# Block one's expert weights in two loads and two stores per piece, each behind a step of the recurrence, and the last loads of expert weights without their in-flight limit

## The chip, the cores and the metric

The kernel runs as one program on the 8 cores of one Trainium2 chip. Each core works alone; no data passes between cores. Two cores share one batch of the input. The metric is the device time of the slowest core, in microseconds. Three timed runs of the kernel before gave a median of 1134.62 us (1132.9 to 1135.37).

## The reference

The reference is a chain of four small blocks over x, 4 batches of 512 tokens of width 256, with a condition vector of 256 per batch. The kernel computes, per batch:

- block 0: a low-rank linear map made from the condition (two factors of rank 8 from a two-layer network), then a mixture of 8 experts (width 64, top 2) on each token;
- block 1: an LSTM over the 512 tokens with hidden width 256, then a mixture of 10 experts on its output (2 shared, 8 routed with top 2), each an RMS norm, a 256 by 1024 product, a gelu and a 1024 by 256 product;
- block 2: a recurrent cell without history (one tanh layer), then 8 experts with a 256 by 256 product each (top 2);
- block 3: two low-rank maps from the condition, then a shared and 8 routed gated networks with layer norm (top 1), applied to selected tokens.

Each block's condition part feeds its expert part, and the result is added to x. The LSTM is the only part in which a token waits for the token before it (here with its experts; the gated sum over the top 2 is left out):

```python
def step(carry, xp_t):
    prev_h, prev_c = carry
    h_bar = xp_t + prev_h @ Wh
    i = jax.nn.sigmoid(h_bar[:, 0:Hdim])
    f = jax.nn.sigmoid(h_bar[:, Hdim:2 * Hdim])
    o = jax.nn.sigmoid(h_bar[:, 2 * Hdim:3 * Hdim])
    g = jnp.tanh(h_bar[:, 3 * Hdim:4 * Hdim])
    next_c = f * prev_c + i * g
    next_h = o * jnp.tanh(next_c)
    return ((next_h, next_c), next_h)
_, hs = jax.lax.scan(step, (h0, c0), xs)
...
xn = _rmsnorm(x, g)
h = jnp.einsum('btc,ech->bteh', xn, W1) + b1
h = jax.nn.gelu(h, approximate=False)
return jnp.einsum('bteh,ehc->btec', h, W2) + b2
```

## The kernel before

A core runs the LSTM of its batch over all 512 tokens and the experts for half of them. Every fp32 weight is split into two fp16 numbers, a high and a low part, and each product is three fp16 matmuls.

**The start** (to about 58 us) loads the factors and the resident weights and prepares the first 32 tokens.

**The recurrence** is `step(t)` on each engine, 512 times. TensorE adds the gate products into the banks LGA, LGB and LGO, VectorE reduces them (L1100), ScalarE takes the tanh (L851, L853, L856), and VectorE writes the new state H (L1113 to L1119), which the next step's matmuls read. The semaphore `l_pre[2]` counts the steps whose last matmul is done. Other work stands in the slots between the steps, in an order that is fixed when the kernel is built.

**Steps 0 to 226** are the list OPENING. Each of its 227 entries is a slot: a stage of block 0 for tile 1, 2 or 3 (128 tokens each), and at most one item of other work. The items are ("late", k), ("misc", k), ("set", k), ("row", k) and ("mat", k). A set item is one of 144 pieces in which the streamed weights of the experts are split: ScalarE makes the high part and a scaled copy for GpSimd (L839, L844), VectorE the low part of most columns, and GpSimd that of 240 columns (`set_low`, L758) one item later. There are 48 units of three pieces. SyncE loads a unit (512 KB, L604) into one of three raw buffers and stores the result of an earlier unit (512 KB, L622) to the DRAM tensor split_weights. A row item is a pair of small fp32 matmuls (`factor_column`, L1610) on factors of block 3 that SyncE loads in halves (256 KB, L612).

GpSimd also makes the residual rows that the core owns, once for each of three windows of tokens (`own_rows`): DMAs copy them within SBUF, and when they have landed two multiplies and one add run. `own_rows(0)` stands where tile 1 ends, in slot 47. ScalarE may be two set pieces ahead of GpSimd and no more (`act.wait_ge(p_low, at - 1)`).

**After step 230** the experts run in three chunks of tokens: 115, 78 and 63 rows of the core. Chunks 0 and 1 are spread over the steps that follow. Chunk 2 starts when step 511 is done and has no steps beside it. Each chunk needs all 12 sets of expert weights: 10 for block 1 and one each for blocks 2 and 3. A set has two halves (first product, second product), and `half_set` on SyncE loads a half in four transfers of 256 KB (L680) from split_weights. Six places hold sets, and in the last chunk three more that the recurrence has left (its inputs XP, its weights in WH and WL, and the resident weights). `free` waits until the earlier user of a place is done. `since` gives the step from which a transfer may be issued, or None where no step releases it: that is so for the last ten halves, sets 7 to 11 of chunk 2, which are issued after step 511. A list in_flight holds two transfers (AFLOAT), and before the next one is issued SyncE waits for the older of them:

```python
if len(in_flight) == AFLOAT:
    landed, count = in_flight.pop(0)
    if begin is None or begin + k < T:
        sp.wait_ge(landed, count)
```

Of the kernel before, what the change touches and what calls it, by code (L numbers as in the profile page):

```python
# [240 lines left out]
def opening_plan():  # L241
# [15 lines left out]
    while tiles or other:  # L257
# [3 lines left out]
        if tiles and (due or not other or tiles[0] in light):  # L261
            t = tiles.pop(0)
            done += t not in light
            slots.append((t, other.pop(0) if t in light and other else []))
        else:
            slots.append((None, other.pop(0)))
    return slots


OPENING = opening_plan()  # L270


# [108 lines left out]
def adaln_lstm_moe(nc, a, out, split):  # L381
    with ExitStack() as ctx:
# [203 lines left out]
        def _(sp):  # L586
# [18 lines left out]

            def load_row(h):
# [7 lines left out]
            def store(i):  # L614
# [5 lines left out]
                dst, src = (w.rearrange("p (v c) -> p v c", v=2)[:, :, u % 2 * RU:(u % 2 + 1) * RU]  # L620
                            for w in (split[SPLIT[n], u // 2], EW[u // 2][n % SPLIT_NB][:, :]))
                sp.dma_start(dst, src).then_inc(split_out[n % SPLIT_NB], 16)  # L622

            rows = list(range(2 * (NPAIR - 1) * FUNITS))
            for what, i in RING:
# [9 lines left out]
                elif what == "set":  # L635
                    n, u = divmod(i, UPS)
                    load(what, i, a["stream"][SPLIT[n], :, u * RU:(u + 1) * RU], RU)
# [17 lines left out]
            for i in range(SPLIT_NB):  # L655
                sp.wait_ge(split_out[i], 16 * UPS * (NEW // SPLIT_NB))
# [60 lines left out]
        def _(g):  # L717
# [17 lines left out]
            copied = [0]  # L735

            def own_rows(q):
                lo, n = WINDOWS[q][0], OWN[q]
                g.wait_ge(r_row, rows_done(("tile", (WINDOWS[q][1] - 1) // P), 1))
                for half, dst in enumerate((RW[q], RXO[q])):  # L740
                    at, end = lo + half * n, lo + (half + 1) * n
                    while at < end:
                        to = min(end, (at // P + 1) * P)
                        o = at - lo - half * n
                        g.dma_start(dst[o:o + to - at, :], RXL[at // P][at % P:at % P + to - at, :]).then_inc(both_in, 16)
                        copied[0] += 1
                        at = to
                g.wait_ge(both_in, 16 * copied[0])
                G.tensor_scalar(RXO[q][0:n, :], RXO[q][0:n, :], col("half", 1, 1)[0:n, :], None, ALU.mult).then_inc(own_sum, 1)
                G.tensor_scalar(RW[q][0:n, :], RW[q][0:n, :], col("half", 1, 0)[0:n, :], None, ALU.mult).then_inc(own_sum, 1)  # L750
                g.wait_ge(own_sum, 2 * q + 2)
                G.tensor_tensor(RW[q][0:n, :], RW[q][0:n, :], RXO[q][0:n, :], ALU.add).then_inc(own_row, 1)

# [1459 lines left out]
```

## Time and profile before

| | us, or number |
|---|---|
| median of three timed runs | 1134.62 |
| profiled execution, its own time | 1136.64 |
| its span, slowest core (core 7) | 1134.8 |
| spans of the eight cores | 1123.4 to 1134.8 |
| matmuls and weight loads of TensorE, core 7 | 23,202 and 23,202 |
| first gate tanh of step 0, core 7 | 58.6 |
| first gate tanh of step 511, core 7 | 1028.3 |

In the page, TensorE is busy 87% of the span, VectorE 76%, ScalarE 55%, GpSimd 11%, and the DMA engines move 127 GB/s on the mean. A busy share says little here, since the recurrence keeps three engines passing work to each other. A step is read as the time between two first gate activations (ScalarE, L851, TG<-LGA). The span has three stretches: the start (58 us), 512 steps (970 us, of which OPENING has the first 227), and the last chunk (106 us). In the page's words, SPq is SyncE's queue; q1 are the transfers that SyncE issues, q0 those of GpSimd, and q8 and q14 are transfers of instructions to the engines. "issue" is time in which an engine waited for nothing that the profile names.

### The profile page before, as it was taken

To read this page: it belongs to the slowest core of one execution; us is meant where nothing else is said; L and a number is where in the kernel's file an instruction comes from. 1 tells how busy PE (TensorE), PEld (TensorE's weight loads), DVE (VectorE), ACT (ScalarE), POOL (GpSimd) and SP (SyncE) were. 2 spreads that over 40 slices of the span, in tenths; PEclk is the share of its full clock that TensorE was granted. 3 is DMA by queue.
4 is the path that set the end of the run, shared out by engine and by line. 5 is a ranking of instruction groups with operands and counts; after the bars stand their busy time and mean duration, and the time that the engine had idled before them with its cause. 6 is when DMAs were issued, how large, how long until landed. Compare 5 with 4: busy or idle time off the path is not lost.

```text
span 1134.8 us, 60082 instructions; the slowest of 8 cores (1123.4 to 1134.8 us)
## 1 busy us (share of the span) xinstructions
PE 992.1 (87%) x23202; PEld 874.6 (77%) x23202; DVE 867.6 (76%) x8001; ACT 624.3 (55%) x3370; POOL 125.8 (11%) x186
## 2 busy tenths in 40 slices
PE   6598978899998998889999999988999999898646
PEld 2277867788888887778999898877898888777634
DVE  1588878788888888878888888888788878885425
ACT  1344766677677786845666553433566643334700
POOL 1000232223133232240000000000000000000000
PEclk9555555555555555558999999988899999976966
DMA  8502345565366565434454444201144444543440
GB/s 264 166 3 64 96 141 157 154 176 155 117 184 182 177 185 154 123 96 135 134 143 134 126 146 138 78 31 50 41 125 134 133 124 149 138 155 117 138 125 3
DMA packets 100877, 144.41 MB, mean 127 GB/s; under 512 B 7746, under 2 KB 72930, under 8 KB 100589
## 3 DMA queue, kind: packets, MB, share of 16 engines
q1 hardware_dynamic: 100109, 139.64, 42.3%
q8 instruction: 182, 2.98, 1.1%
q14 instruction: 106, 0.87, 0.3%
q0 software_dynamic: 480, 0.92, 0.3%
HBM read 114.58 MB, written 25.43 MB: 123 GB/s over the span
## 4 chain that ended last, share of the span: by engine, by line
PE 55%; DVE 17%; issue 13%; ACT 10%; DMA 2%; POOL 1%; SPq 1%; DVEq 1%; POOLq 0%
PE LGA L1650 11%; PE LGB L1650 6%; PE LGB L1660 6%; PE LGA L1660 6%; DVE H L1113 5%; PE AP L1610 5%; PE LGO L1650 4%; PE DP L1747 4%; DVE LGO L1100 4%; PE LGO L1660 4%; ACT TOG L853 4%; ACT TC L856 4%; PE DP L1583 2%; PE AP L1747 2%; DMA EW<-in_resident 1%
## 5 line engine op out<-in xcount | busy, mean ns | idle before, releaser
L851 ACT ACTIVATE TG<-LGA 128x3 f32<-128x3 f32 x512 | 88.7, 173 | 358.5 <-DVE LGA L1100 355.5
L1650 PE MATMUL LGA<-H,WL 128*128 128x16 f16 (+1 forms) x3072 | 204.3, 175 | 37.7 <-DVE H L1113 12.8
L1113 DVE SCALAR_TENSOR_TENSOR H<-TOG,TC 128x1 f16<-128x1 f32 x1024 | 154.4, 159 | 78.2 <-ACT TC L856 22.3
L1650 PEld LDWEIGHTS LGA<-H,WL 128*128 128x128 f16 x3072 | 155.8, 101 | 73.1 <-DVE H L1113 58.5
L1650 PE MATMUL LGB<-H,WL 128*128 128x16 f16 (+1 forms) x3072 | 198.3, 173 | 1.8 <-issue 1.8
L1660 PE MATMUL LGB<-H,WH 128*128 128x2 f16 (+1 forms) x3072 | 190.2, 171 | 0.3 <-issue 0.3
L856 ACT ACTIVATE TC<-DC 128x1 f32<-128x1 f32 x1024 | 164.8, 201 | 7.2 <-DVE WORK L1105 0.9
L1660 PE MATMUL LGA<-H,WH 128*128 128x2 f16 (+1 forms) x3072 | 164.0, 171 | 0.0
L1650 PEld LDWEIGHTS LGB<-H,WL 128*128 128x128 f16 x3072 | 157.0, 100 | 2.1 <-issue 2.1
L1660 PEld LDWEIGHTS LGB<-H,WH 128*128 128x128 f16 x3072 | 155.2, 100 | 0.4 <-issue 0.4
L1115 DVE SCALAR_TENSOR_TENSOR HT<-TOG,TC 128x1 f32<-128x1 f32 x1024 | 149.5, 152 | 1.5 <-issue 1.2
L1105 DVE SCALAR_TENSOR_TENSOR WORK<-TG 128x2 f32<-128x2 f32 x1024 | 140.9, 159 | 11.7 <-ACT TG L851 5.3
L758 POOL TENSOR_TENSOR EW<-GL,EW 128x240 f16<-128x240 f32 x144 | 103.7, 721 | 371.7 <-DVE H L1119 371.7
L1119 DVE TENSOR_TENSOR H<-HT,H 128x1 f16<-128x1 f32 x1024 | 142.2, 158 | 0.6
L1650 PE MATMUL LGO<-H,WL 128*128 128x16 f16 (+1 forms) x2048 | 129.6, 173 | 3.5 <-issue 3.4
L1660 PEld LDWEIGHTS LGA<-H,WH 128*128 128x128 f16 x3072 | 131.3, 100 | 0.7
L1660 PE MATMUL LGO<-H,WH 128*128 128x2 f16 (+1 forms) x2048 | 124.3, 170 | 1.3 <-issue 1.3
L1100 DVE TENSOR_REDUCE LGA<-LGA 128x3 f32<-128x6 f32 x512 | 86.8, 169 | 44.0 <-PE LGA L1660 29.5
L1670 PE MATMUL LGA<-XP,IDH 128*128 128x6 f16 x512 | 93.9, 183 | 21.0 <-ACT TG L851 10.1
L1100 DVE TENSOR_REDUCE LGO<-LGO 128x2 f32<-128x4 f32 x512 | 86.6, 169 | 22.7 <-PE LGO L1660 6.0
L853 ACT ACTIVATE TOG<-LGO 128x2 f32<-128x2 f32 x512 | 88.1, 172 | 21.6 <-DVE LGO L1100 6.0
L1670 PEld LDWEIGHTS LGA<-XP,IDH 128*128 128x128 f16 x512 | 67.5, 132 | 36.8 <-ACT TG L851 30.2
(317 smaller groups left out, 2859.1 us busy)
## 6 DMA issues: line engine op xcount, KB each, us to landing
EW<-split_weights SPq DMA_DIRECT2D x244, 256.0 KB, 3.8
EW<-in_stream SPq DMA_DIRECT2D x48, 512.0 KB, 5.1
split_weights<-EW SPq DMA_DIRECT2D x48, 512.0 KB, 6.3
EW<-in_factors SPq DMA_DIRECT2D x32, 256.0 KB, 5.6
EW<-in_factors SPq DMA_DIRECT2D x8, 512.0 KB, 13.3
EW<-in_resident SPq DMA_DIRECT2D x7, 512.0 KB, 13.0
XP<-split_weights SPq DMA_DIRECT2D x8, 256.0 KB, 3.4
EW<-in_tmpw SPq DMA_DIRECT2D x6, 256.0 KB, 8.3
```

Of the source, the lines that this page charges most:

```text
L758: G.tensor_tensor(lo_[:, w:], SCALED[SET_PIECES.index((n, u, k)) % 2], hi[:, w:], ALU.subtract).then_inc(p_low, 1)
L851: A_.activation(TG[:, 4 * c:4 * c + 3], (LGA, LGB)[c][:, 8:11], ACT.Tanh, scale=1.0 / 128).then_inc(l_gate[c], 1)
L853: A_.activation(TOG[:, :], LGO[:, 8:10], ACT.Tanh, scale=1.0 / 128).then_inc(l_gate[2], 1)
L856: A_.activation(TC[:, c:c + 1], DC[:, c:c + 1], ACT.Tanh, scale=0.5).then_inc(l_tanh[c], 1)
L1100: V.tensor_reduce(bank[:, 8:8 + m], bank[:, 0:2 * m].rearrange("p (m v) -> p m v", v=2), AX.X, ALU.add).then_inc(summed, 1)
L1105: V.scalar_tensor_tensor(WORK[:, 2 * c:2 * c + 2], TG[:, 4 * c:4 * c + 2], 1.0, TG[:, 4 * c + 2:4 * c + 4], ALU.add, ALU.mult, accum_out=D ...
L1113: V.scalar_tensor_tensor(h16[:, c, 0:1], TOG[:, c:c + 1], 1.0, TC[:, c:c + 1], ALU.add, ALU.mult).then_inc(l_hi[c], 1)
L1115: V.scalar_tensor_tensor(hv[:, c:c + 1], TOG[:, c:c + 1], 1.0, TC[:, c:c + 1], ALU.add, ALU.mult).then_inc(l_h[c], 1)
L1119: V.tensor_tensor(h16[:, c, 1:2], hv[:, c:c + 1], h16[:, c, 0:1], ALU.subtract).then_inc(l_lo[c], 1)
L1650: ins = PE.matmul(dst, wh(WL, c, at + k), src, start=False, stop=False)
L1660: ins = PE.matmul(dst, wh(WH, c, at + k), src, start=False, stop=last)
L1670: PE.matmul(bank[:, 0:2 * m], IDH[:, :], inputs, start=not (t >= WINDOWS[0][1]), stop=False)
```

## The change

Five things are changed.

1. In OPENING a row item no longer goes with the set item that it was tied to. It goes to the next slot that has a set item and no tile stage.
2. A unit of set weights is loaded in two transfers of 256 KB and not in one of 512 KB (`load_set`). From the fourth unit on, the first waits until the step behind the slot in which the buffer's last piece is finished is done, the second for one step more.
3. A unit is stored in two transfers, the high and the low parts, which wait for the two steps after those.
4. `own_rows(0)` is taken apart: its three copies, two multiplies and add stand in six slots of tile 2 that have no item.
5. In `half_set` the wait for the older transfer in flight is now left out where no step releases the transfer; before it was kept there.

```diff
@@ opening_plan
-        h, side = divmod(k, ROW_EVERY)
-        other.append([("set", k)] + ([("row", 2 * h + side)] if side < 2 and h < 2 * C * R else []))
+        other.append([("set", k)])
+    rows = []
...
+        for kind, k in item:
+            h, side = divmod(k, ROW_EVERY)
+            if kind == "set" and side < 2 and h < 2 * C * R:
+                rows.append(2 * h + side)
+        if t is None and rows and item[0][0] == "set":
+            item = item + [("row", rows.pop(0))]
...
+PARTS_IN = 2
+
+def slot_behind(k):
+    at = next(n for n, (_, others) in enumerate(OPENING) if ("set", k) in others)
+    return next((n for n in range(at + 1, len(OPENING)) if OPENING[n][1] or not OPENING[n][0]), len(OPENING))
...
+            def load_set(i):
+                n, u = divmod(i, UPS)
+                r, use = ring("set", i)
+                sp.wait_ge(raw_free[r], use)
+                if i >= RS:
+                    sp.wait_ge(p_low, NPIECE * (i - RS + 1))
+                for k in range(PARTS_IN):
+                    if i >= RS:
+                        sp.wait_ge(l_pre[2], slot_behind(NPIECE * (i - RS + 1) - 1) + 1 + k)
+                    w = RU // PARTS_IN
+                    sp.dma_start(RAW[r][:, k * w:(k + 1) * w], a["stream"][SPLIT[n], :, u * RU + k * w:u * RU + (k + 1) * w]).then_inc(raw_in[r], 16)
...
@@ store
-                dst, src = (w.rearrange("p (v c) -> p v c", v=2)[:, :, u % 2 * RU:(u % 2 + 1) * RU]
-                            for w in (split[SPLIT[n], u // 2], EW[u // 2][n % SPLIT_NB][:, :]))
-                sp.dma_start(dst, src).then_inc(split_out[n % SPLIT_NB], 16)
+                for v in range(2):
+                    if i + RS < NEW * UPS:
+                        sp.wait_ge(l_pre[2], slot_behind(NPIECE * (i + 1) - 1) + 3 + v)
+                    o = v * HW + u % 2 * RU
+                    sp.dma_start(split[SPLIT[n], u // 2, :, o:o + RU], EW[u // 2][n % SPLIT_NB][:, o:o + RU]).then_inc(split_out[n % SPLIT_NB], 16)
...
@@ half_set
-                        if begin is None or begin + k < T:
+                        if begin is not None and begin + k < T:
                             sp.wait_ge(landed, count)
...
@@ gpsimd, in the loop over OPENING
-                if tile == (1, len(PLAN["tile", 1]) - 1):
-                    own_rows(0)
+                if tile and tile[0] == 2 and not others:
+                    k = sum(1 for x, y in OPENING[:t] if x and x[0] == 2 and not y)
+                    if k < len(parts_of_rows(0)):
+                        row_part(0, k)
+                    elif k in (4, 5):
+                        row_half(0, k - 4)
+                    elif k == 6:
+                        row_add(0)
```

How the instructions move, at three places. GpSimd at the end of tile 1, before: RW0 and EW15 hold the rows of the core, EW15 also x; the rows with EW10 and EW01 are set pieces.

```order
L758 TENSOR_TENSOR EW10<-GL1,EW10 128x240 [waits e_gain,l_lob]
L745 DMA RW0<-EW15 115x256 [waits r_row]
L745 DMA EW15<-EW15 13x256
L745 DMA EW15<-EW15 102x256
L749 TENSOR_SCALAR EW15<-EW15,COL 115x256 [waits both_in]
L750 TENSOR_SCALAR RW0<-RW0,COL 115x256
L752 TENSOR_TENSOR RW0<-RW0,EW15 115x256 [waits own_sum]
L758 TENSOR_TENSOR EW01<-GL0,EW01 128x240 [waits e_gain,l_lob]
```

The same engine in tile 2, after:

```order
L782 DMA RW0<-EW15 115x256 [waits r_row]
L806 TENSOR_TENSOR EW01<-GL0,EW01 128x240 [waits e_gain,l_lob]
L806 TENSOR_TENSOR EW01<-GL1,EW01 128x240 [waits e_gain,l_lob]
L806 TENSOR_TENSOR EW01<-GL0,EW01 128x240 [waits e_gain,l_lob]
L782 DMA EW15<-EW15 13x256
L806 TENSOR_TENSOR EW01<-GL1,EW01 128x240 [waits e_gain,l_lob]
L806 TENSOR_TENSOR EW11<-GL0,EW11 128x240 [waits e_gain,l_lob]
L782 DMA EW15<-EW15 102x256
```

The wait for the copies (both_in) no longer follows them directly; the first multiply stands five set pieces behind the last copy.

SyncE around one unit of OPENING, before: EW03 is a raw buffer, EW13 the half buffer of a row load, and split_weights<-EW11 a store.

```order
L604 DMA EW03<-in_stream 128x1024 [waits p_low,raw_free0]
L612 DMA EW13<-in_factors 128x512 [waits half_free1]
L622 DMA split_weights<-EW11 256x1x1024 [waits p_low,raw_free0]
L604 DMA EW03<-in_stream 128x1024 [waits p_low,raw_free1]
L622 DMA split_weights<-EW11 256x1x1024 [waits p_low,raw_free1]
```

And after, the same two units:

```order
L633 DMA EW03<-in_stream 128x512 [waits l_preo,p_low,raw_free0]
L633 DMA EW03<-in_stream 128x512 [waits l_preo]
L641 DMA EW13<-in_factors 128x512 [waits half_free1]
L653 DMA split_weights<-EW11 128x1024 [waits l_preo,p_low,raw_free0]
L653 DMA split_weights<-EW11 128x1024 [waits l_preo]
L633 DMA EW03<-in_stream 128x512 [waits l_preo,p_low,raw_free1]
L633 DMA EW03<-in_stream 128x512 [waits l_preo]
L653 DMA split_weights<-EW11 128x1024 [waits l_preo,p_low,raw_free1]
L653 DMA split_weights<-EW11 128x1024 [waits l_preo]
```

Each transfer but the row's now waits for a step (l_preo).

SyncE in the last chunk, before: XP, WH and WL are the places that the recurrence has left, EW00 and EW10 the two halves of the first place.

```order
L680 DMA WL<-split_weights 128x1024 [waits w_in081]
L680 DMA EW00<-split_weights 128x2x512 [waits w_in080,a_fill]
L680 DMA EW00<-split_weights 128x2x512 [waits w_in081]
L680 DMA EW00<-split_weights 128x2x512 [waits w_in000]
L680 DMA EW00<-split_weights 128x2x512 [waits w_in001]
L680 DMA EW10<-split_weights 128x2x512 [waits w_in000,d_fill]
```

After:

```order
L711 DMA XP<-split_weights 128x2x512 [waits l_preo]
L711 DMA XP<-split_weights 128x2x512 x3
L711 DMA WH<-split_weights 128x1024 [waits l_preo]
L711 DMA WH<-split_weights 128x1024
L711 DMA WL<-split_weights 128x1024 x2
L711 DMA EW00<-split_weights 128x2x512 [waits a_fill]
L711 DMA EW00<-split_weights 128x2x512 x3
L711 DMA EW10<-split_weights 128x2x512 [waits d_fill]
```

The waits on w_in are gone; those on a_fill and d_fill, which say that a place is free, are left.

## Rows read from the trace of the kernel before

**Rows 1.** Cores: span and mean granted TensorE clock.
```profile
core 5: 1134.7 us, clock 0.745
```

**Rows 2.** Core 7, ScalarE in time order, slots 48 and 49: start us, us, engine.
```profile
150.80 0.17 ACT L851 ACTIVATE TG<-LGA 128x3 f32<-128x3 f32 x1 [0.19 <-DVE LGA L1100]
157.58 0.50 ACT L844 ACTIVATE GL<-EW,GAIN 128x240 f32<-128x240 f32 x1 [5.57 <-POOL EW L758]
157.98 0.15 ACT L851 ACTIVATE TG<-LGA 128x3 f32<-128x3 f32 x1
```

**Rows 3.** Core 7, first gate tanh of slots 82, 83, 168 to 172.
```profile
220.63 0.17 ACT L851 ACTIVATE TG<-LGA 128x3 f32<-128x3 f32 x1 [0.72 <-DVE LGA L1100]
223.65 0.17 ACT L851 ACTIVATE TG<-LGA 128x3 f32<-128x3 f32 x1 [1.43 <-DVE LGA L1100]
...
379.25 0.17 ACT L851 ACTIVATE TG<-LGA 128x3 f32<-128x3 f32 x1 [0.72 <-DVE LGA L1100]
381.42 0.17 ACT L851 ACTIVATE TG<-LGA 128x3 f32<-128x3 f32 x1 [0.56 <-DVE LGA L1100]
383.87 0.17 ACT L851 ACTIVATE TG<-LGA 128x3 f32<-128x3 f32 x1 [0.86 <-DVE LGA L1100]
386.32 0.17 ACT L851 ACTIVATE TG<-LGA 128x3 f32<-128x3 f32 x1 [0.86 <-DVE LGA L1100]
388.10 0.17 ACT L851 ACTIVATE TG<-LGA 128x3 f32<-128x3 f32 x1 [0.17 <-DVE LGA L1100]
```

**Rows 4.** Waits of core 7, 100 to 490 us: us in total, times, longest.
```profile
PE LGO L1650 <- issue: 2.4, 1, 2.4
...
PE LGO L1670 <- issue: 1.3, 1, 1.3
...
PE LGB L1650 <- issue: 0.6, 1, 0.6
PE LGO L1660 <- issue: 0.6, 1, 0.6
```

**Rows 5.** DMA of 208.3:216.1, then of 216.1:218.7 (packets, MB, share); TensorE behind them.
```profile
q1 hardware_dynamic: 532, 1.27, 72.1%
...
q8 instruction: 1, 0.02, 2.4%
...
218.61 0.24 PE L1650 MATMUL LGO<-H,WL 128*128 128x1 f16 x3 [2.38 <-issue]
```

**Rows 6.** DMA issues of 100 to 490 us (us to landing); L680's issue (ns); q8, whole span.
```profile
EW<-in_stream SPq DMA_DIRECT2D x47, 512.0 KB, 5.1
split_weights<-EW SPq DMA_DIRECT2D x47, 512.0 KB, 6.3
...
L680 SPq DMA_DIRECT2D EW<-split_weights x244: 517/518/1933, 503.6 to 1098.9; - x122
...
q8 instruction: 182, 2.98, 1.1%
```

**Rows 7.** Core 7, TensorE in time order in the last chunk, the three long waits.
```profile
1065.53 0.20 PE L1747 MATMUL DP<-GL,XP 128*128 128x63 f16 x1 [1.39 <-issue]
...
1080.21 0.21 PE L1747 MATMUL DP<-GH,EW 128*128 128x63 f16 x1 [9.33 <-issue]
...
1094.64 0.39 PE L1747 MATMUL DP<-EW,ZL 128*63 128x256 f16 x1 [7.99 <-DMA EW<-split_weights]
```

**Rows 8.** Waits of TensorE on core 5 from 1050 us on.
```profile
PE DP L1747 <- issue: 10.8, 2, 9.1
PE DP L1747 <- DMA EW<-split_weights: 6.3, 1, 6.3
```

**Rows 9.** Windows: us, PE, PEld, DVE, ACT, POOL busy, PEclk, DMA share, GB/s.
```profile
5.00:35.00 30.00, 22.23 (x54) 8.03 (x54) 5.32 (x11) 5.82 (x13) 1.24 (x3) 0.95 0.99 309
...
1045.90:1071.00 25.10, 23.59 (x768) 23.28 (x765) 13.65 (x47) 22.74 (x95) 0.00 (x0) 1.00 0.45 133
...
1080.21:1082.93 2.72, 2.72 (x48) 2.56 (x48) 0.00 (x0) 0.00 (x0) 0.00 (x0) 0.50 0.61 188
```

More of the change, by code:

```diff
@@ L263, in opening_plan @@
             done += t not in light
-            slots.append((t, other.pop(0) if t in light and other else []))
+            item = other.pop(0) if t in light and other else []
         else:
-            slots.append((None, other.pop(0)))
+            t, item = None, other.pop(0)
+        for kind, k in item:
[4 more added lines that the diff above has]
+            item = item + [("row", rows.pop(0))]
+        assert not (rows and any(kind == "mat" for kind, _ in item))
+        slots.append((t, item))
+    assert not rows
     return slots
 OPENING = opening_plan()
+PARTS_IN = 2
+def slot_behind(k):
+    at = next(n for n, (_, others) in enumerate(OPENING) if ("set", k) in others)
+    return next((n for n in range(at + 1, len(OPENING)) if OPENING[n][1] or not OPENING[n][0]), len(OPENING))
 A_STAGES = ("up", "z2", "mid", "nT")
@@ L636, in _ @@
                     n, u = divmod(i, UPS)
-                    load(what, i, a["stream"][SPLIT[n], :, u * RU:(u + 1) * RU], RU)
+                    load_set(i)
                     while rows and ROW_EVERY * rows[0] <= NPIECE * i + 1:
@@ L743, in own_rows, with row_part, row_half, row_add @@
                         to = min(end, (at // P + 1) * P)
-                        o = at - lo - half * n
-                        g.dma_start(dst[o:o + to - at, :], RXL[at // P][at % P:at % P + to - at, :]).then_inc(both_in, 16)
-                        copied[0] += 1
+                        cuts.append((dst, at - lo - half * n, at, to - at))
                         at = to
-                g.wait_ge(both_in, 16 * copied[0])
-                G.tensor_scalar(RXO[q][0:n, :], RXO[q][0:n, :], col("half", 1, 1)[0:n, :], None, ALU.mult).then_inc(own_sum, 1)
-                G.tensor_scalar(RW[q][0:n, :], RW[q][0:n, :], col("half", 1, 0)[0:n, :], None, ALU.mult).then_inc(own_sum, 1)
+                return cuts
+            def row_part(q, k):
+                dst, o, at, m = parts_of_rows(q)[k]
+                if k == 0:
+                    g.wait_ge(r_row, rows_done(("tile", (WINDOWS[q][1] - 1) // P), 1))
+                g.dma_start(dst[o:o + m, :], RXL[at // P][at % P:at % P + m, :]).then_inc(both_in, 16)
+            def row_half(q, half):
+                n = OWN[q]
+                g.wait_ge(both_in, 16 * sum(len(parts_of_rows(p)) for p in range(q + 1)))
+                dst = (RXO, RW)[half][q][0:n, :]
+                G.tensor_scalar(dst, dst, col("half", 1, 1 - half)[0:n, :], None, ALU.mult).then_inc(own_sum, 1)
+            def row_add(q):
+                n = OWN[q]
                 g.wait_ge(own_sum, 2 * q + 2)
                 G.tensor_tensor(RW[q][0:n, :], RW[q][0:n, :], RXO[q][0:n, :], ALU.add).then_inc(own_row, 1)
+            def own_rows(q):
+                for k in range(len(parts_of_rows(q))):
+                    row_part(q, k)
+                for half in range(2):
+                    row_half(q, half)
+                row_add(q)
             def set_low(n, u, k):
```

11 lines of the change are left out of this document (5 added, 6 removed).

## The prediction

> **What bounds the kernel now.** I read the spans of the cores first. Core 7 ends last, at 1134.8 us, and core 5 at 1134.7 [rows 1]. The sum below is made on core 7 and then carried to core 5. Next I took the time between two first gate activations as the time of a step. A slot with a set piece and nothing else takes 388.10 - 386.32 = 1.78 us [rows 3]. That is the floor: in the page's list of costliest groups the state, the matmuls on it, the reduce and the tanh each wait only for each other. So a change in OPENING gains only what stands above 1.78 us in a slot. Three kinds of excess are touched here.
>
> The first is one long slot. In slot 49 ScalarE stands 5.57 us before it may write its scaled copy, and GpSimd is named as the releaser; the step takes 157.98 - 150.80 = 7.18 us [rows 2]. GpSimd is then inside own_rows(0), where it waits for its copies. The second is slots in which TensorE has a tile stage and a row item: slots 169 and 170 take 383.87 - 381.42 = 2.45 and 386.32 - 383.87 = 2.45 us, and slot 82 takes 223.65 - 220.63 = 3.02 us, where slot 168, the same stage of tile 3 with a set piece but no row, takes 381.42 - 379.25 = 2.17 us [rows 3]. The third is idle time of TensorE that the list of waits puts down to issue, 2.4 + 1.3 + 0.6 + 0.6 = 4.9 us of core 7 in the stretch of OPENING [rows 4].
>
> That third kind is a late load of instructions. Up to 216.1 us the DMA engines moved 1.27 MB for SyncE at 72% and nothing of q8; after it, with the transfers drained, one packet of 0.02 MB on q8 ran, and TensorE went on at 218.61, after 2.38 us idle [rows 5]. So the packet stood behind the data that had been issued before it.
>
> Last, the last chunk, read from TensorE in time order. It has no steps beside it. TensorE stands three times, 1.39, 9.33 and 7.99 us [rows 7]. The long two stand before the first matmul of a product on newly loaded weights. The short one stands inside a product, between a matmul on GH and one on GL of the same weights, where no semaphore is waited for: it is a late load of instructions too. On core 5 the long two are 9.1 and 6.3 us and the short one 10.8 - 9.1 = 1.7 [rows 8]. The DMA engines in that stretch are busy 0.45 of the time at 133 GB/s, while at the start of the kernel, with many transfers issued and not landed, they moved 309 GB/s at 0.99 [rows 9]. The chunk is bound by two transfers in flight, and not by the engines that move them.
>
> **The change part by part.**
>
> *own_rows(0) taken apart.* The wait on the copies leaves slot 49, where it made the step 7.18 - 1.78 = 5.4 us longer. In the new order the first multiply stands five set pieces behind the last copy, over 8 us of steps, so the copies have landed. The instructions are the same, in slots in which GpSimd has no piece. I take -5.4 us. Should a multiply still hold a piece up, GpSimd's lead of two pieces covers it.
>
> *Row items moved.* Slots 169 and 170 fall to the floor of their stage. Slot 82 falls to 2.17. The gain is 0.85 + 2 x (2.45 - 1.78) = 2.2 us. The four small matmuls go to slots with only a set piece, which cost 1.78 with or without them. I take -2.2 us. The half buffers are freed up to four slots later than before, and the next half then has four slots (7 us) for its load; the loads of 512 KB beside it take 5.1 us [rows 6].
>
> *Loads and stores in two, each behind a step.* The bytes stay. In the worst case before, a load, a row load and a store stood together (1.27 MB in [rows 5]); now at most two or three of 256 KB do. Bounds of the gain on core 7: 0, if two in flight hold a packet of instructions as long as four did, and 4.9, if no late packet is left [rows 4]. I take 60%, -3 us, as a burst half as long should make most packets early enough. On the cost side, a second half of a unit is issued at least five slots (8.9 us) before its first piece, against 5.1 us for a load of twice the size to land [rows 6]; the stores are needed much later. SyncE waits in order, so a load behind a store is late when the store is, but the next load's step is not before the store's. I take 0.
>
> *The last chunk.* From step 511 on, 12 transfers (sets 7 and the first half of 8) have free places and go out at the pace of SyncE, 0.52 us each [rows 6]: 3.1 MB, at 309 GB/s some 10 us, by about 1040. The other 28 each wait for a place. Experts go at 25.1 us for 768 matmuls, 96 an expert, so 3.1 us each [rows 9], and the places of experts 1, 2 and 3 come free about 1049, 1052 and 1055. All 28 could land by about 1067 (7.3 MB, 24 us from 1043 on). The half that the 9.33 us waited for is set 9's second, the 25th to 28th transfer of the 40, needed at 1070.9 and landed by 1058 or so; that of the 7.99 us is set 10's second, needed 9.3 us earlier than now, about 1077. Both waits go: -17.3 us [rows 7]. Behind the 9.33 us the granted clock was 0.50, the lower of its two levels (1.2 GHz), and expert 9's second product took 2.72 us for 48 matmuls; at the rate of the stretch before it, at 1.00 (2.4 GHz), half of 96 matmuls is 1.5 us [rows 9]: -1.2 us. Nothing is taken for the products that follow.
>
> Against that stands a cost that the row of before does not show in this place. q8 brought 182 packets [rows 6] for the 46,404 matmuls and weight loads of the page, so a packet holds 255 of them. In 1045.90:1071.00 TensorE runs 1,533 [rows 9], a packet in 4.2 us, 3.9 without the short wait; and from a packet's start to TensorE's going on it was 2.4 us [rows 5]. With the DMA engines busy without a break, a packet stands behind data. The short wait, 1.4 us now, bounds the cost as a whole from below at 0. Upper bound: it waits for the whole backlog. That is on the mean 5 us between 1046 and 1067 (24 transfers of 0.85 us issued in 0.52 each, as the places come free). A packet then comes each 5 + 2.4 = 7.4 us and not each 3.9, so 21 us yield 2.8 packets and not 5.4, which is 2.6 x 3.9 = 10 us. I take 4 us, so 2.6 more than now: nearer to the row in which a packet behind 1.27 MB cost 2.38 us once [rows 5]. The chunk's sum is -17.3 - 1.2 + 2.6 = -15.9 us on core 7, and -15.4 - 1.2 + 2.3 = -14.3 us on core 5.
>
> *The Trainium skill on this.* The row shows a packet of instructions that starts only when 1.27 MB of data have drained [rows 5]. The Trainium skill (DMA: Bandwidth & Descriptors, Queues, rings and completion order) says that each DMA engine takes turns between the queues that have work, a packet at a time. By that rule a load of instructions would wait for one packet of data and not for the backlog. This trace does not agree at 216 us. By the rule the 4 us would be 0, which is rival C; by the row I keep them.
>
> *Sum.* Core 7: 1134.8 - 5.4 - 2.2 - 3 - 15.9 = 1108.3 us. Core 5: the same first three terms, 1134.7 - 10.6 - 14.3 = 1109.8 us, now the slowest. The profiled execution took 1136.64, 1.8 more than its span, and the median of the runs is 2.0 below it. So 1109.8 + 1.8 - 2.0 = 1109.6, and I say 1110 us.
>
> **The rivals.**
>
> *A. Instructions behind the whole backlog.* In the last chunk the upper bound holds: 10 us and not 4, so 1116 us. For it: the packet at 216 us waited for everything in front [rows 5], and the backlog will be larger than any now. Against: no row shows a packet of instructions in a backlog this deep, so the whole of it is an extrapolation.
>
> *B. The pacing does nothing.* A transfer of 256 KB lands in more than two steps, so two or three still overlap without a gap, and a packet waits as before: +3 us, 1113 us. For it: the share of the DMA engines stays what it is.
>
> *C. Instructions are never late in the last chunk, by turns between queues.* +0 and not +4, and in OPENING the full 4.9: 1110 - 4 - 2 = 1104 us. Against it is the row at 216 us.
>
> *D. More in flight is no faster.* Pieces of 1 KB, read by eight cores at once, stay near 150 GB/s. Then the chunk gains nothing: 1110 + 14 = 1124 us. For it: 188 GB/s is the most that a window of the chunk shows [rows 9]. Against: 309 GB/s at the start, also on eight cores at once, and a share of 0.45 for 133 GB/s, which is near 300 at full share [rows 9].
>
> *E. Slower: the paced loads come late.* SyncE holds a load until its step and has only 8.9 us left. If a second half took 10 us or more to land, ScalarE would wait in each of 45 units. From 9.5 us on (0.6 us x 45 = 27 us) the gain is eaten; at 10 us it is 50 us, so 1160 us. Against: 5.1 us for twice the size, and stores of 6.3 us [rows 6].
>
> **How the numbers follow.** The forecast (1105 to 1113) has 0.45, A 0.15, B 0.12, C 0.14, D 0.08, E 0.03; 0.03 are left for a gain that something unseen takes back. The range has to leave out at most 2 in 10: from 1101 (C, with 3 us for the unknown clock in the last products) to 1120 (A with B, 1119). D and E lie above it. A measurement of this kernel tells about 0.2% (2.3 us) from no change. All cases but E and the rest are faster by more: faster 0.94, same 0.02, slower 0.04. Without the last chunk's term the gain would be 10.6 us, so two independent terms would have to fail for no change.
>
> **What would show it.** In the profile after: slot 49 takes 1.78 us and no wait of ScalarE on GpSimd above 1 us is left; slots 82, 169 and 170 take 2.17, 1.78 and 1.78; the issue waits of TensorE between 100 and 490 us fall from 4.9 to about 2; the first gate tanh of step 511 on core 7 comes near 1018. In the last chunk, the 9.33 and 7.99 us waits are gone, 309 GB/s or near it stands in its first 40 us, the last load lands before 1070 less the shift, and several short issue waits of TensorE sum to some 4 us. The prediction is wrong if the waits on split_weights are still there at half their length, if the issue waits in the last chunk sum to over 8 us, or if ScalarE waits for in_stream in OPENING.

## The result, and the profile after

The changed kernel took 1114.95 us (median of four runs, 1114.19 to 1117.61), the kernel before 1133.76 (four runs on the same chip). The ratio is 0.9837, with a 95% interval of 0.9816 to 0.9859, so 18.8 us were gained. The forecast of 1110 us missed by 5 us. The measured time lies inside the range, but it is nearer to rival A (1116) than to the forecast.

The spans, against core 5's 1134.7 us in [rows 1]:

```profile
core 3: 1112.9 us, clock 0.742
core 7: 1107.8 us, clock 0.749
```

Three things are read from the profile after. The first is the opening, on core 7: the first gate tanhs of slots 49, 50, then 82, 83, then 169, 170, 171 (start us, us; the bracket is the idle time before it).

```profile
149.72 0.17 ACT L905 ACTIVATE TG<-LGA 128x3 f32<-128x3 f32 x1 [0.19 <-DVE LGA L1154]
151.50 0.17 ACT L905 ACTIVATE TG<-LGA 128x3 f32<-128x3 f32 x1 [0.19 <-DVE LGA L1154]
...
210.99 0.17 ACT L905 ACTIVATE TG<-LGA 128x3 f32<-128x3 f32 x1 [0.73 <-DVE LGA L1154]
213.16 0.17 ACT L905 ACTIVATE TG<-LGA 128x3 f32<-128x3 f32 x1 [0.57 <-DVE LGA L1154]
...
371.31 0.17 ACT L905 ACTIVATE TG<-LGA 128x3 f32<-128x3 f32 x1 [0.56 <-DVE LGA L1154]
373.10 0.17 ACT L905 ACTIVATE TG<-LGA 128x3 f32<-128x3 f32 x1 [0.19 <-DVE LGA L1154]
374.89 0.17 ACT L905 ACTIVATE TG<-LGA 128x3 f32<-128x3 f32 x1 [0.19 <-DVE LGA L1154]
```

Slot 49 takes 1.78 us (7.18 in [rows 2]), slot 82 2.17 us (3.02 in [rows 3]), slots 169 and 170 1.79 each (2.45 each). These are the forecast's values.

The waits of TensorE between 100 and 490 us on core 7, in full. No row ends in "issue" any more; [rows 4] had 4.9 us of them:

```profile
PE LGA L1724 <- ACT TG L905: 3.8, 9, 0.6
PE LGA L1704 <- DVE H L1167: 3.5, 11, 0.7
PE DP L1893 <- DVE HS L1310: 0.4, 1, 0.4
PE LGO L1724 <- ACT TOG L907: 0.3, 1, 0.3
```

The second thing is a cost that was not forecast. In slot 71, GpSimd adds up the core's own rows (L793), which before stood in slot 47. The timeline of core 7 there:

```profile
190.47 0.71 POOL L793 TENSOR_TENSOR RW<-RW,EW 115x256 f32<-115x256 f32 x1
190.51 0.70 DVE L1159 SCALAR_TENSOR_TENSOR WORK<-TG 128x2 f32<-128x2 f32 x1
191.14 0.07 DVE L1159 DVE_READ_ACCUMULATOR WORK<-TG 128x1 f32 x1
191.14 0.15 DVE L1159 SCALAR_TENSOR_TENSOR WORK<-TG 128x2 f32<-128x2 f32 x1
```

VectorE's two products of 128x2 do the same work. The second takes 0.15 us, and the first, which starts beside GpSimd's add, 0.70 us: it ends 0.03 us after the add does. The step takes 2.33 us and not 1.78. In slots 64 and 67, which have the two multiplies, the fastest core's step went from 1.99 to 2.17 and from 2.07 to 2.29 us. Together that is 0.95 us.

The third is the last chunk. On core 7 it is 106.5 us from the first gate tanh of step 511 to the end before (1134.8 - 1028.3), and 94.6 after (1107.8 - 1013.2). The waits of TensorE in 1030:1062, first of core 7, then of core 3, then the longest one of core 3 in the timeline:

```profile
PE DP L1801 <- issue: 3.2, 1, 3.2
PE AP L1801 <- issue: 2.3, 2, 1.6
...
PE AP L1801 <- issue: 5.9, 2, 4.3
PE DP L1801 <- issue: 2.1, 1, 2.1
...
1043.48 0.20 PE L1801 MATMUL AP<-QL,EW 128*128 128x63 f16 x1 [4.34 <-issue]
```

The waits of 9.33 and 7.99 us of [rows 7] are gone. In their place stand gaps in the middle of products, on weights that have long landed: 5.5 us on core 7 and 8.0 on core 3. The DMA queues during the longest gap of core 7 (1048.2:1050.9), and below them TensorE and its clock in four windows. The columns are as in [rows 9]; the first window is of the kernel before, the other three are of the changed one. The first two hold the same 889 matmuls, from the first of expert 0's second product to the last of expert 9's:

```profile
q1 hardware_dynamic: 901, 0.87, 100.7%
q8 instruction: 1, 0.02, 2.3%
...
1041.84:1082.93 41.09, 30.37 (x889) 29.93 (x888) 15.39 (x53) 24.89 (x102) 0.00 (x0) 0.83 0.50 147
...
1026.73:1064.32 37.59, 31.55 (x889) 30.78 (x888) 15.42 (x53) 25.69 (x102) 0.00 (x0) 0.88 0.65 196
...
1052.60:1056.00 3.40, 3.40 (x70) 3.40 (x67) 1.16 (x4) 2.46 (x10) 0.00 (x0) 0.50 0.53 180
1056.10:1059.50 3.40, 3.40 (x115) 3.32 (x112) 1.75 (x6) 3.13 (x13) 0.00 (x0) 1.00 0.02 5
```

While TensorE stands, the queue of the transfers uses the DMA engines without a break, and one packet of instructions gets through. The same in core 3's longest gap, which begins at 1039.14 us and ends at 1043.48: the queues in 1039.1:1041.2, then in 1041.2:1042.2, where the packet runs.

```profile
q1 hardware_dynamic: 425, 0.41, 96.4%
...
q1 hardware_dynamic: 263, 0.25, 88.5%
q8 instruction: 1, 0.02, 5.8%
```

TensorE goes on 1.3 us after the end of that packet. Behind the gap the granted clock is 0.50 (1.2 GHz), and 70 matmuls run in the time in which 115 run at 1.00 (2.4 GHz). The same 889 matmuls keep TensorE busy 1.2 us longer than before. Not all of that comes from the gap: the stretch of lower clock in which they begin reaches 5.4 us into them (to 1032.1 us) and reached 4.1 us before (to 1045.9).

### The profile page after: what moved, and what is told of

It is laid out like the page before. It is cut to its first block, busy times and chain, and to the rows that moved or that the text cites. A ratio compares the mean times of both kernels' runs of the same rounds, so it can differ in the third digit from the quotient of the medians.

```text
span 1112.9 us, 60168 instructions; the slowest of 8 cores (1107.8 to 1112.9 us)
## 1 busy us (share of the span) xinstructions
PE 991.3 (89%) x23202; PEld 875.6 (79%) x23202; DVE 869.4 (78%) x8001; ACT 625.9 (56%) x3370; POOL 125.5 (11%) x186
## 4 chain that ended last, share of the span: by engine, by line
PE 56%; DVE 17%; issue 12%; ACT 10%; DMA 2%; SPq 1%; POOL 1%; DVEq 1%; POOLq 0%
PE LGA L1704 11%; PE LGB L1704 6%; PE LGB L1714 6%; PE LGA L1714 6%; DVE H L1167 5%; PE AP L1664 5%; PE LGO L1704 5%; DVE LGO L1154 4%; PE LGO L1714 4%; PE DP L1801 4%; ACT TOG L907 4%; ACT TC L910 4%; PE AP L1801 2%; PE DP L1637 2%; DMA EW<-in_resident 1%
## 5 line engine op out<-in xcount | busy, mean ns | idle before, releaser
L1704 PEld LDWEIGHTS LGO<-H,WL 128*128 128x128 f16 x2048 | 91.8, 100 | 2.0 <-issue 2.0
```

The source lines that it names most:

```text
L1704: ins = PE.matmul(dst, wh(WL, c, at + k), src, start=False, stop=False)
```

## The experiments

Five measures are used below; all are worked out from the trace, core by core, and are means over the eight cores of one profile where nothing else is said. *Step 511* is the first gate tanh of step 511, and *tail* the time from it to the end of the core's span. *Chunk gaps* are the idle times of TensorE above 0.4 us that the profile puts down to issue, in 14 to 47 us after step 511, in the products of block 1's experts. *Data waits* are TensorE's later waits for weights, like the 9.33 and 7.99 us of [rows 7]. *Opening excess* is the time by which single slots of OPENING take over 0.2 us longer than the same slot on the fastest core of the profile, slot 49 left out. The same slots are slow on some cores and not on others, so this should hold the late instructions and not the work; TensorE's issue waits between 60 and 490 us fall with it (4.8 us a core before, 1.3 after).

### The two halves of the change apart

```diff
@@ tail_only: the kernel before
-                        if begin is None or begin + k < T:
+                        if begin is not None and begin + k < T:
                             sp.wait_ge(landed, count)
@@ opening_only: the changed kernel, the same two lines the other way
```

> The kernel before with the fifth change alone: in the last chunk no transfer waits for an older one. Theory: the two halves of the change add up, and the last chunk gained only about 10 us in the changed kernel (time from the first gate tanh of step 511 to the end: 102.8 to 109.3 us on the eight cores before, 94.6 to 98.5 after), because late instruction loads and the lower clock behind them take back 4 to 6 us of the 14 to 17 us of data waits. So here: that time again 94.6 to 98.5 us, step 511 at 1020 to 1030 us as before, 1124 us, ratio 0.991. Rival: the last chunk's term of the prediction (14 to 16 us) holds when it stands alone, and is spoilt in the changed kernel by something that the opening's change moved: 1119 us, ratio 0.987.

> The changed kernel with the wait for the older transfer put back in the last chunk, so changes 1 to 4 alone. Theory: step 511 at 1013 to 1016 us as in the changed kernel, the last chunk as in the kernel before (103 to 109 us), ratio 0.992 (1126 us; 8 to 10 us gained). The first gate tanh of slot 49 to 50 takes 1.78 us, slots 82, 169, 170 take 2.17, 1.78, 1.78. Rival: if the last chunk had gained 15 us in the changed kernel, only 4 us would be left for this part, ratio 0.9965.

The fifth change alone: ratio 0.9912 (0.9882 to 0.9943). Changes 1 to 4 alone: 0.9914 (0.9886 to 0.9943). The two gains, 0.9% each, add up to the whole within the intervals.

| mean of the cores | step 511 | tail | chunk gaps | data waits |
|---|---|---|---|---|
| before | 1024.9 | 105.5 | 1.9 | 16.2 |
| tail_only | 1023.2 | 96.3 | 7.2 | 0 |
| opening_only | 1014.7 | 107.0 | 1.2 | 18.1 |
| changed | 1014.6 | 95.7 | 6.7 | 0 |

So the tail falls by 9.2 us with the old opening and by 11.3 us with the new one. The opening does not spoil the last chunk; that rival falls.

### What the gaps in the last chunk come from

The theory is that packets of instructions stand behind the transfers of weights. Its rival is that TensorE outruns its instruction loads anyway, now that no long data wait lets them catch up.

```diff
@@ tail_small
+                    if begin is None and at != INPUTS_PLACE:
+                        dst, src = dst[0:8], src[0:8]
                     sp.dma_start(dst, src).then_inc(ready, 16)
```

> The changed kernel, where 32 of the 40 transfers issued after step 511 carry 8 of the 128 partitions (16 KB and not 256 KB); the experts then multiply what the places held before. The number of transfers, of matmuls and of instructions is the same. Theory: the waits of TensorE for nothing in the last chunk (5.5 to 8 us a core, in gaps of 0.7 to 4.3 us between 24 and 45 us after step 511) come from instruction packets that stand behind the data of these transfers, so they fall to 1.5 us or less, the lower clock behind them goes, and the time from step 511 to the end falls from 94.6 to 98.5 us to 87 to 90 us. Rival: TensorE outruns the instruction loads as such, as it now has no long data wait in which they catch up; then the gaps stay at 5 us or more without the data.

This kernel leaves out 120 of the 128 partitions of 32 transfers, so the experts multiply mostly what the places held before. With the bytes the data packets fall as well, from 7883 to 667 on core 0.

The chunk gaps fell to 0.07 us and the tail to 86.6 us (85.2 to 87.9 on the eight cores); the ratio is 0.9714 (0.9668 to 0.976, two runs). The first two and the only "issue" row of TensorE's waits on core 0 in 1030:1075, and the queues in that window:

```profile
PE AP L1803 <- DVE QL L1395: 1.5, 1, 1.5
PE AP L1803 <- DVE QL L1188: 0.8, 1, 0.8
...
PE DP L1803 <- issue: 0.4, 1, 0.4
...
q1 hardware_dynamic: 667, 0.47, 4.4%
q8 instruction: 8, 0.13, 1.3%
```

There are as many transfers, matmuls and packets of instructions as in the changed kernel. With the data gone, the gaps are gone. The rival falls: with the DMA engines nearly idle, TensorE at full speed outruns its instruction loads by these 0.07 us and no more. The data cost the chunk 9 us (95.7 - 86.6), of which 6.7 are the gaps. The rest, 2.4 us, is time in which TensorE is busy: from expert 0's second product on, the same 889 matmuls keep it busy for 32.3 us in the changed kernel and for 29.9 here, with 10.3 and 4.5 us of the stretch at the lower clock.

The packets themselves show the cause. The changed kernel has 27 chunk gaps on its eight cores. They stand in four places of TensorE's order of matmuls and weight loads, the same on every core and 250 to 254 of these apart, which is about one packet of instructions. Each of the 27 ends 1.3 to 1.6 us after the end of a 16 KB packet on q8. From TensorE's first instruction behind such a place to the start of the next packet it takes, on the mean of 40 packets, 1.4 us with the transfers cut and 3.1 us in the changed kernel. An estimate from these numbers: 1.4 us, 1.1 us for the packet and 1.4 us behind it are 3.9 us, and TensorE uses a packet up in 3.9 us at the higher clock. So next to nothing is left over, and a delay behind data soon becomes a gap.

### How many transfers in flight

Here each transfer issued after step 511 gets a semaphore of its own (eight are enough, in turn), and the wait for the older ones comes back with a limit of 3, 4 or 6 in place of 2.

```diff
+TAIL_FLOAT = 4
...
-                    if len(in_flight) == AFLOAT:
+                    if len(in_flight) >= (AFLOAT if begin is not None else TAIL_FLOAT):
                         landed, count = in_flight.pop(0)
-                        if begin is not None and begin + k < T:
+                        if begin is None or begin + k < T:
                             sp.wait_ge(landed, count)
```

> The changed kernel once more, beside the three kernels with a limit on the transfers in flight in the last chunk, so that they can be compared on one chip. Every theory expects 0.984 of the kernel before, 94.6 to 98.5 us from step 511 to the end, and 5.5 to 8 us of waits of TensorE for nothing in the last chunk.

> The same with at most 6 in flight. Theory: the backlog without a limit is about 6 transfers on the mean, so this is near the changed kernel: instruction waits 4.5 to 7 us, 93 to 97 us from step 511 to the end, ratio 0.983. Rival (the rate alone makes the packets late): equal to 4 in flight within 1 us.

> The changed kernel with at most 4 transfers in flight in the last chunk (before: 2, changed: no limit); each has a semaphore of its own there. Theory: an instruction packet waits for what is in flight before it, at most 4 x 0.85 = 3.4 us and not the backlog of 5 us and more, while 4 in flight still keep the DMA engines full: last load landed at 43 to 47 us after step 511, no data wait, instruction waits 3 to 5 us, the time from step 511 to the end 91 to 94 us, ratio 0.981. Rival: not the number in flight but the rate of the data (some 300 GB/s) makes the packets late; then 4 in flight cost as much as no limit, 5.5 to 8 us, ratio 0.984.

> The same with at most 3 in flight. Theory: a packet waits 2.6 us at most; the rate falls to some 225 GB/s (two gave 133 to 188), so the last load lands at 50 to 54 us after step 511; instruction waits 1.5 to 3 us; if set 10's second half (the 36th of the 40) is not late, the time from step 511 to the end is 90 to 92 us, ratio 0.979 to 0.980. Rival: the places come free so late that 225 GB/s bring a data wait of 2 us or more back before the product of set 10, which takes the gain: 0.983 or more.

| in flight | us to landing | chunk gaps | data waits | last load lands | tail | ratio (95%) |
|---|---|---|---|---|---|---|
| 2 (opening_only) | 3.5 to 3.7 | 1.2 | 18.1 | 74.0 | 107.0 | 0.9914 |
| 3 | 4.0 to 5.1 | 2.6 | 4.5 | 60.0 | 94.1 | 0.9809 (0.9785 to 0.9833) |
| 4 | 4.5 to 5.4 | 5.6 | 0 | 52.7 | 92.9 | 0.9820 (0.9804 to 0.9837) |
| 6 | 5.6 to 6.7 | 7.2 | 0 | 45.2 | 95.3 | 0.9843 (0.9827 to 0.9860) |
| no limit (after_again) | 6.5 to 7.6 | 7.6 | 0 | 44.2 | 96.3 | 0.9847 (0.9821 to 0.9872) |

"Us to landing" is the median of a core's transfers from 14 us after step 511 on, lowest and highest core; "last load lands" counts from step 511. The gaps grow with the time that a transfer needs to land, from 1.2 to 7.6 us. Core 0's rows, TensorE's waits for nothing and the landing of 256 KB: first the changed kernel (1030:1076), then 4 in flight (1028:1075).

```profile
PE DP L1801 <- issue: 3.8, 2, 3.5
PE AP L1801 <- issue: 3.7, 2, 2.8
EW<-split_weights SPq DMA_DIRECT2D x24, 256.0 KB, 7.5
...
PE DP L1818 <- issue: 4.4, 3, 1.7
PE AP L1818 <- issue: 1.4, 2, 0.9
EW<-split_weights SPq DMA_DIRECT2D x28, 256.0 KB, 5.1
```

The expected values for 3 in flight were too good in two ways: the last load landed at 60 us and not at 50 to 54, and the data wait that the rival named was there, 4.5 us. With 4 in flight the gaps were above the 3 to 5 us expected, and with 6 they were just above the 4.5 to 7. The kernels with 3 and with 4 have the lowest ratios so far; they are not told apart, and their intervals overlap a little with that of no limit. The theory's rival, that the rate alone makes packets late, is not told apart cleanly by these times: a lower limit lowers the rate too. The two kernels at nearly the same rate (last load at 45.2 and 44.2 us) have nearly the same gaps, which both would say.

The packets say more. From TensorE's first instruction behind one of the places above to the start of the next packet it takes 1.5 us with 2 in flight, 1.8 with 3, 2.4 with 4, 2.9 with 6 and 3.2 with no limit. Of these, take only the packets during whose wait the transfers kept the DMA engines busy for over 0.9 of the time: 2.4 us with 4 in flight (8 packets), 3.3 with 6 (17) and 3.9 with no limit (19). So at the same share a deeper backlog holds a packet back longer. This was looked for after the runs, and 8 packets are few.

### A version faster than both

With 3 in flight, the 4.5 us wait stands before the product on set 10's second half. In the order of the loads, set 11's first half comes before it and is needed later.

```diff
-                  [(8, 0), (9, 0), (8, 1), (10, 0), (9, 1), (11, 0), (10, 1), (11, 1)])
+                  [(8, 0), (9, 0), (8, 1), (10, 0), (9, 1), (10, 1), (11, 0), (11, 1)])
@@ limit3_swap_gate, this as well, on GpSimd
                     elif k in (4, 5):
+                        g.wait_ge(l_lo[1], t + 2)
                         row_half(0, k - 4)
                     elif k == 6:
+                        g.wait_ge(l_lo[1], t + 2)
                         row_add(0)
```

> At most 3 transfers in flight in the last chunk, and set 10's second half loaded before set 11's first half, not behind it. With 3 in flight the waits for instructions fell to 2.6 us a core on the mean (5.6 with 4 in flight, 6.7 to 7.6 without a limit), but a data wait of 4.5 us stood before the product on set 10's second half, the 33rd to 36th of the 40 transfers. Theory: four transfers earlier at some 1.2 us each take that wait away, no other data wait takes its place (set 11 is used some 10 us later), and the time from step 511 to the end falls from 94.1 to 90 us, ratio 0.977 to 0.978. Rival: set 11's first half comes late instead and the wait only moves: 94 us and 0.981 again.

> The same, and the two multiplies and the add of the core's own rows on GpSimd each wait for the step's last write of the state, as the set pieces do. In the changed kernel slots 64, 67 and 71 take 0.18, 0.22 and 0.55 us longer than the same slots before; in slot 71 VectorE's first product takes 0.70 us and not 0.15 while GpSimd's add (0.71 us) runs. Theory: the two engines exclude each other on such operations, so the add behind the state's last write costs nothing and slot 71 falls from 2.32 to 1.78 us; the multiplies (0.93 us) still reach into the next step, so 0.1 to 0.2 us stay in slots 64 and 67, or in those behind them. 0.5 to 0.9 us less than without it. Rival: the add delays the step by something that it always takes (its reads of the same memory, say), wherever it stands: 2.32 us there or in the slot behind.

The swap took the data wait away (0.2 us left) and nothing took its place: tail 90.4 us, ratio 0.9774 (0.9744 to 0.9805). The chunk gaps were 3.9 us in this profile and 3.2 in that of the kernel with the wait on GpSimd as well, against 2.6 with 3 in flight and the old order; whether the data wait gave the instruction loads time there, or one profile differs from the next by this much, was not tested.

With the wait on GpSimd, slot 71 takes 1.78 us again and slot 67 2.10 on the fastest core (2.29 without). GpSimd's add on core 7:

```profile
193.67 0.72 POOL L810 TENSOR_TENSOR RW<-RW,EW 115x256 f32<-115x256 f32 x1 [1.07 <-DVE H L1192]
```

It now starts behind the state's last write, and ends 0.2 us into the next step, as VectorE's first product there starts. So the add costs nothing by itself and 0.55 us where it meets VectorE's product. The Trainium skill (SBUF — State Buffer, "SBUF: two separate sides") says that an operation of VectorE with two inputs in SBUF and one of GpSimd that reads SBUF exclude each other for the whole instruction. The trace agrees: 0.70 us beside an add of 0.71, and 0.15 us without it. In time the wait could not be told from nothing: ratio 0.9776 (0.9749 to 0.9803), since 0.9 us is less than the interval's half. Both kernels are 0.6 to 0.7% faster than the changed one (0.9837, 0.9847), each measured against the kernel before in its own session.

### What part of the pacing helps in the opening

```diff
@@ halves_ungated and halves_ungated2: load_set
-                    if i >= RS:
-                        sp.wait_ge(l_pre[2], slot_behind(NPIECE * (i - RS + 1) - 1) + 1 + k)
@@ and store
-                    if i + RS < NEW * UPS:
-                        sp.wait_ge(l_pre[2], slot_behind(NPIECE * (i + 1) - 1) + 3 + v)
@@ whole_paced
-PARTS_IN = 2
+PARTS_IN = 1
```

> The changed kernel with the loads and stores of a unit still in two halves, but without their waits for steps of the recurrence (they go out as soon as the buffer is free or the piece is done). Theory: it is the spacing of the transfers that lets the instruction loads through, so the time that single slots of the opening take over the fastest core's time for the same slot goes from a mean of 2.5 us a core back to 4 or more, and step 511 comes 2 to 4 us later than in the changed kernel: ratio to the kernel before 0.986 to 0.987. Rival: the pacing does nothing, and the halving or chance brought the smaller excess: ratio 0.984 as the changed kernel.

> The kernel with the loads and stores of a unit in halves but without their waits for steps, once more. In its first profile single slots of the opening took 4.0 us a core (mean of the eight) over the fastest core's time for the same slot; in seven profiles of kernels with the waits for steps this was 0.4 to 1.8 us, mean 1.4, and in the two with whole, unpaced units 5.3 and 3.2. Its timed ratio could not tell (0.980 to 0.988). Theory: the pacing is what brings 2 to 3 us, so 3 us or more again, and a ratio 0.002 above the changed kernel's 0.984 to 0.985. Rival: the first profile was chance: under 2 us.

> The changed kernel with each unit loaded in one transfer of 512 KB again, which still waits for its step; the stores stay in two paced transfers. With halves and no pacing the random excess of single slots of the opening was 4.0 and 3.2 us a core (mean of the eight), with halves and pacing 0.4 to 2.5 in nine profiles, mean 1.6, with whole unpaced units 5.3 and 3.2. Theory: what helps is that transfers do not stand together, and a load of 512 KB alone still holds a packet of instructions for half as long again as one of 256 KB does: 1.5 to 3 us. Rival one: the size counts, and a whole load spoils the gain: 3.2 us or more. Rival two: only the pacing counts: under 1.7 us. The ratio (0.984 to 0.986) cannot tell these apart.

| | opening excess, mean of the cores, us | step 511 | ratio (95%) |
|---|---|---|---|
| whole, unpaced (before, tail_only) | 5.3, 3.2 | 1024.9, 1023.2 | |
| halves, unpaced | 4.0, 3.2 | 1017.2, 1018.2 | 0.9841 (0.9803 to 0.9879), 0.9822 (0.9798 to 0.9847) |
| whole loads, paced | 3.1 | 1016.0 | 0.9845 (0.9828 to 0.9861) |
| halves, paced (nine profiles) | 0.4 to 2.5, mean 1.6 | 1013.9 to 1017.0 | 0.9837, 0.9847 |

Halves and pacing together save 2.6 us a core on the mean (4.2 to 1.6). The two unpaced profiles with whole units also lack changes 1 and 4, whose transfers differ; in the changed kernel itself taking the pacing away costs 2.0 us (3.6 and not 1.6). Of the profiles with only one of the two or none, none lies under 3.1 us, and of the nine with both none lies above 2.5; so each alone does little. With whole loads the stores stayed in two paced halves, and the 3.1 us lie just outside the 1.5 to 3 us that were expected. That is measured in the slots only: the time of the slowest core does not show it (0.9822 to 0.9847 without pacing or halves, 0.9837 and 0.9847 with both). A profile with whole loads is a single one, and its 3.1 us is 0.6 us above the highest with halves.

## Why the prediction was right or wrong, point by point

| term | forecast, core 7 | measured, core 7 | mean of the cores |
|---|---|---|---|
| slot 49 | -5.4 | -5.4 | |
| own rows in slots 64, 67, 71 | 0 | +0.95 | +0.95 |
| row items | -2.2 | -2.2 | -2.2 |
| pacing | -3 | -4.5 | -2.6 |
| data waits of the last chunk | -17.3 | -17.3 | -16.2 |
| late instructions in it | +2.6 | +4.1 | +4.9 |
| clock in it | -1.2 | +1.2 | |

**own_rows(0).** The wait went as forecast. "The instructions are the same, in slots in which GpSimd has no piece" was wrong: they were costed as if only GpSimd's own time mattered, but in slots 64, 67 and 71 they ran beside VectorE's products. This is 0.95 us of the miss.

**Row items.** Right, slot by slot.

**Pacing.** The size was right on the mean. The reason given, a burst half as long, was only half of it: halves without pacing, and whole loads with it, each gave only about 1 us or less of the 2.6. Rival B falls in the profile; the timed runs could not have refuted it. Rival E did not occur: in 100:490 a half lands in 3.7 us at the median and ScalarE waits for no load.

**The last chunk, data.** Right: both waits are gone on every core, and the last load lands 42.5 us after step 511 on core 7. The transfers land at 244 GB/s on the mean (40 of 262 KB in 43 us), less than the 309 that was used, but enough. Rival D is out.

**The last chunk, instructions.** This is the term that was mis-sized. The forecast said 4 us; the gaps are 5.5 us on core 7, 8.0 on core 3 and 6.7 on the mean of the cores (7.6 in the second profile). The upper bound of 10 us was sounder than the choice "nearer to the row in which a packet cost 2.38 us once": that row is the cost of one packet behind 1.27 MB, and the chunk needs a packet every 4 us or so behind a backlog in which a transfer takes 7 us to land. The forecast named over 8 us of these waits as a sign of being wrong: core 3 stands on that line, and three cores of the second profile are above it, the highest at 10.7 us. Rival A was nearer the mechanism, with two thirds of its price: packets start later the more transfers are in flight. That a packet waits for the whole of the backlog is not shown. Rival C is refuted. The gaps go from 0.07 us with hardly any data to 7.6 with no limit. By the rule of turns between queues in the Trainium skill (DMA: Bandwidth & Descriptors, "Queues, rings and completion order") a packet of instructions would wait for one packet of data, however many transfers stand in the other queue. The runs do not agree with it.

**The clock.** The step that failed is the gain of 1.2 us. Expert 9's second product was indeed no longer at 0.50, but the longest gap of core 7 was followed by such a stretch elsewhere, 3.4 us of it. On the eight cores 13 of the 27 gaps were. On core 7 the same 889 matmuls took 31.55 us of TensorE and not 30.37, in part because they also began with 1.3 us more of the lower clock. The forecast saw only the stretch of lower clock that a removed wait takes with it, not the one that a new wait brings.

**The sum.** Core 7's tail fell by 11.9 us and not by 15.9 (-17.3 + 4.1 + 1.2 = -12.0). The first gate tanh of its step 511 came at 1013.2, not at 1018. 2.8 us lie behind OPENING and 1.2 at the start, where nothing was changed and the time differs from one run to the next; the rest is the pacing, 1.5 us more than forecast, less the 0.95 us of the own rows. So core 7 came out at 1107.8 (forecast 1108.3), by two errors that cancel there. Core 3, with 8.0 us of gaps and a tail of 98.5 us, became the slowest. Over the eight cores, step 511 came 10.2 us earlier on the mean (forecast 10.6), and the tail fell by 9.8 us (forecast 14.3 and 15.9 on two cores). So the 5 us between 1110 and 1114.95 lie in the last chunk.

## What to carry to other kernels

Lifting a limit on transfers in flight removes data waits, but the engines' own instructions come over the same DMA engines: while TensorE runs small matmuls at full speed, a deep backlog turns a part of the gain into short waits for instructions and a lower clock behind some of them. Keep as many transfers in flight as the first late operand needs and no more, and order them by the time at which they are needed. Here 3 in flight and the new order together beat "no limit" by 0.6 to 0.7%; 4 in flight with the new order was not run. When work is moved on GpSimd, look at what VectorE does at that moment, and put it behind the write on which the next engine waits.

## What the runs showed of the hardware that was not expected

- With 32 of 40 transfers cut to 16 KB, TensorE ran the ten experts' products with 0.07 us of gaps; with the full transfers and no limit, 6.7 to 7.6 us. A packet of instructions is 16 KB, and eight of them were all that the window of 45 us needed on core 0.
- Each of the 27 gaps of the changed kernel ends 1.3 to 1.6 us after the end of such a packet. With the transfers cut to 16 KB the next packet starts 1.4 us after TensorE's first instruction of a new one, so it comes hardly ahead of its use.
- The gaps rise with the time from issue to landing: 3.5 to 3.7 us gave 1.2, 4.5 to 5.4 gave 5.6, and 6.2 to 7.6 gave 6.7 to 7.6.
- A product of 128x2 on VectorE takes 0.15 us, and 0.70 us when GpSimd's add of 115x256 starts 0.04 us before it.
- What stays open: how much of a packet's delay is the depth of the backlog and how much the share of the DMA engines in use. The limits changed both together; at a share above 0.9 the start of a packet came after 2.4, 3.3 and 3.9 us with 4, 6 and no limit in flight, which speaks for the depth.
